# Norm pass and one quantiser step on ScalarE, and another group order in the last head pair

## What was changed

The last pass of both norms goes from VectorE (subtract, then multiply) to ScalarE (one activation with a scale and a bias for each row), for which VectorE makes the negative mean and GpSimd multiplies it by the root. The quantiser's step `max(b, 1) * HALF_MAGIC` goes to ScalarE as `relu(HALF_MAGIC * b - HALF_MAGIC)`, and the two steps behind it put the constant back with a scalar operand, so VectorE has seven steps, of which it waits for ScalarE ahead of the sixth. The last pair takes its groups in the order 0, 1, 4, 2, 5, 3, 6, 7. The step table has new durations and dependencies, so the orders are laid out anew.

```diff
-QSTEPS = 8
-ORDER = [4, 0, 5, 1, 6, 2, 7, 3]
+QSTEPS = 7
+ORDERS_OF_PAIRS = [[4, 0, 5, 1, 6, 2, 7, 3]] * LAST + [[0, 1, 4, 2, 5, 3, 6, 7]]
+LAST_ORDER = ORDERS_OF_PAIRS[LAST]
...
-    big = [877, 179, 424, 908, 526, 642, 1046, 962]
-    small = [414, 175, 248, 440, 533, 603, 507, 508]
+    big = [880, 180, 430, 900, 525, 900, 900]
+    small = [414, 175, 248, 460, 400, 450, 450]
...
-        steps[("ln0a", x)] = Step(v, 1060, [("add", LAST, g)] + old("sum", 3), 6)
-        steps[("rs0", x)] = Step(pl, 300, [("ln0a", x)], 0)
-        steps[("ln0b", x)] = Step(v, 900, [("rs0", x)], 6)
+        steps[("ln0a", x)] = Step(v, 1250, [("add", LAST, g)], 6)
+        steps[("rs0", x)] = Step(pl, 1000, [("ln0a", x)], 0)
+        steps[("ln0b", x)] = Step(a, 900, [("rs0", x)] + old("sum", 3), 1)
...
+            if s == 5:
+                steps[("e0", x)] = Step(a, 390, [last], 0)
+                after.append(("e0", x))
...
-        steps[("fin0", x)] = Step(pl, 1000, [last] + old("turn0", 1), 0)
+        steps[("fin0", x)] = Step(pl, 600, [last] + old("turn0", 1), 0)
...
+            if s == 5:
+                steps[("e1", x)] = Step(a, 760, [last], 0)
+                after.append(("e1", x))
...
-        steps[("fin1", x)] = Step(pl, 2700, [last], 0)
+        steps[("fin1", x)] = Step(pl, 1450, [last], 0)
...
-        steps[("ln1b", x)] = Step(v, 760, [("rs1", x)], 5)
+        steps[("ln1b", x)] = Step(a, 900, [("rs1", x)], 3)
...
                 pool.tensor_tensor(rstd[w][:, g, :], veps[w][:, g, :], neg_half[:, :],
-                                   ALU.pow).then_inc(rstd_ready[w], 1)
+                                   ALU.pow).then_inc(root_ready[w], 1)
+                pool.wait_ge(root_ready[w], x + 1)
+                pool.tensor_tensor(nbias[w][:, g, :], nmean[w][:, g, :], rstd[w][:, g, :],
+                                   ALU.mult).then_inc(rstd_ready[w], 1)
...
+            def above_one(w, q, b):
+
+                act.wait_ge(power_ready[w], q + 1)
+                act.activation(b, b, ACT.Relu, bias=neg_magic[:, 0:1], scale=HALF_MAGIC).then_inc(magic_ready[w], 1)
+
+            def norm_apply(w, x, g):
...
+                for t in range(GT):
+                    ins = act.activation(dst[:, t, :], src[:, t, :], ACT.Identity, bias=nbias[w][:, g, t:t + 1],
+                                         scale=rstd[w][:, g, t:t + 1])
+                ins.then_inc(normed[w], 1)
...
-                    ins = dve.tensor_scalar(b, b, 1.0, HALF_MAGIC, ALU.max, ALU.mult)
-                elif st == 6:
-                    ins = dve.tensor_tensor(a, a, b, ALU.add)
+                    dve.wait_ge(magic_ready[w], q + 1)
+                    ins = dve.scalar_tensor_tensor(out=a, in0=b, scalar=HALF_MAGIC, in1=a, op0=ALU.add, op1=ALU.add)
                 else:
-                    dve.tensor_tensor(a, a, b, ALU.subtract).then_inc(on_grid[w], 1)
+                    dve.scalar_tensor_tensor(out=a, in0=a, scalar=HALF_MAGIC, in1=b, op0=ALU.subtract,
+                                             op1=ALU.subtract).then_inc(on_grid[w], 1)
...
+                dve.tensor_scalar(nmean[w][:, g, :], mv[w][:, g, :, 0], -1.0, None, ALU.mult)
                 dve.tensor_scalar(veps[w][:, g, :], mv[w][:, g, :, 1], EPS, None, ALU.add).then_inc(var_ready[w], 1)
-
-            def norm_apply(w, x, g):
...
-                for t in range(GT):
-                    ins = dve.tensor_scalar(dst[:, t, :], src[:, t, :], mv[w][:, g, t, 0:1],
-                                            rstd[w][:, g, t:t + 1], ALU.subtract, ALU.mult)
-                ins.then_inc(normed[w], 1)
```

More of the change, by code:

```diff
@@ L37 @@
 BELOW_ONE = 1.0 - 2.0 ** -23
-QSTEPS = 8
-ORDER = [4, 0, 5, 1, 6, 2, 7, 3]
+QSTEPS = 7
+ORDERS_OF_PAIRS = [[4, 0, 5, 1, 6, 2, 7, 3]] * LAST + [[0, 1, 4, 2, 5, 3, 6, 7]]
+LAST_ORDER = ORDERS_OF_PAIRS[LAST]
+SEQUENCE = [(p, g) for p in range(PAIRS) for g in ORDERS_OF_PAIRS[p]]
+PLACE = {pg: n for n, pg in enumerate(SEQUENCE)}
 PROJECTIONS = [("q", 0), ("k", 0), ("q", 1), ("k", 1)]
 MAX_RUN = 6
+BUFFER = {0: 0, 1: 1, 2: 0, 3: 1, 4: 2, 5: 3, 6: 2, 7: 3}
 def n_chunks(g):
@@ L74, in turned_cols @@
     return 2 * GQ if j <= GT * g else GQ
[L77 to L82, removed]
+RUN_KEYS = [(p, g, k) for p, g in SEQUENCE for k in range(len(runs(g)))]
+RUN_NUMBER = {key: n for n, key in enumerate(RUN_KEYS)}
 @dataclass
@@ L102, in feed_forward_steps @@
     v, a, pl, pe = ("DVE",), ("ACT",), ("POOL",), ("PE",)
-    big = [877, 179, 424, 908, 526, 642, 1046, 962]
-    small = [414, 175, 248, 440, 533, 603, 507, 508]
-    for x, g in enumerate(ORDER):
+    big = [880, 180, 430, 900, 525, 900, 900]
+    small = [414, 175, 248, 460, 400, 450, 450]
+    for x, g in enumerate(LAST_ORDER):
         def old(name, d, *rest):
             return [(name, x - d) + rest] if x >= d else []
-        steps[("ln0a", x)] = Step(v, 1060, [("add", LAST, g)] + old("sum", 3), 6)
-        steps[("rs0", x)] = Step(pl, 300, [("ln0a", x)], 0)
-        steps[("ln0b", x)] = Step(v, 900, [("rs0", x)], 6)
+        steps[("ln0a", x)] = Step(v, 1250, [("add", LAST, g)], 6)
+        steps[("rs0", x)] = Step(pl, 1000, [("ln0a", x)], 0)
+        steps[("ln0b", x)] = Step(a, 900, [("rs0", x)] + old("sum", 3), 1)
         last = ("ln0b", x)
         for s in range(QSTEPS):
-            steps[("q0", x, s)] = Step(v, small[s], [last] + (old("fin0", 1) if s == 1 else old("q0", 1, QSTEPS - 1)), 6)
+            after = [last] + (old("fin0", 1) if s == 1 else old("q0", 1, QSTEPS - 1))
+            if s == 5:
+                steps[("e0", x)] = Step(a, 390, [last], 0)
+                after.append(("e0", x))
+            steps[("q0", x, s)] = Step(v, small[s], after, 6)
             last = ("q0", x, s)
-        steps[("fin0", x)] = Step(pl, 1000, [last] + old("turn0", 1), 0)
+        steps[("fin0", x)] = Step(pl, 600, [last] + old("turn0", 1), 0)
         steps[("turn0", x)] = Step(pe, 300, [("fin0", x)] + old("up", 2, 1), 0, (("tc0", x),), "full")
-        steps[("tc0", x)] = Step(a, 300, [("turn0", x)], 3)
+        steps[("tc0", x)] = Step(a, 380, [("turn0", x)], 1)
         for t in range(GT):
@@ L120, in feed_forward_steps @@
                                        0, (("silu", x, t), ("prod", x, t)), "full")
-            steps[("silu", x, t)] = Step(a, 380, [("up", x, t)], 0)
+            steps[("silu", x, t)] = Step(a, 460, [("up", x, t)], 0)
             steps[("prod", x, t)] = Step(v, 520, [("silu", x, t)] + ([("prod", x, 0)] if t else []), 0)
@@ L124, in feed_forward_steps @@
         for s in range(QSTEPS):
-            steps[("q1", x, s)] = Step(v, big[s], [last] + (old("fin1", 1) if s == 1 else old("q1", 1, QSTEPS - 1)), 4)
+            after = [last] + (old("fin1", 1) if s == 1 else old("q1", 1, QSTEPS - 1))
+            if s == 5:
+                steps[("e1", x)] = Step(a, 760, [last], 0)
+                after.append(("e1", x))
+            steps[("q1", x, s)] = Step(v, big[s], after, 4)
             last = ("q1", x, s)
-        steps[("fin1", x)] = Step(pl, 2700, [last], 0)
+        steps[("fin1", x)] = Step(pl, 1450, [last], 0)
         for t in range(GT):
@@ L130, in feed_forward_steps @@
                                           0, (("tc1", x, t),), "full")
-            steps[("tc1", x, t)] = Step(a, 520, [("turn1", x, t)], 3)
+            steps[("tc1", x, t)] = Step(a, 640, [("turn1", x, t)], 1)
         steps[("down", x)] = Step(pe, 700, [("tc1", x, 0), ("tc1", x, 1)], 0, (("sum", x),), "full")
-        steps[("sum", x)] = Step(v, 420, [("down", x)], 0)
-        steps[("ln1a", x)] = Step(v, 1060, [("sum", x)], 5)
-        steps[("rs1", x)] = Step(pl, 300, [("ln1a", x)], 0)
-        steps[("ln1b", x)] = Step(v, 760, [("rs1", x)], 5)
+        steps[("sum", x)] = Step(v, 420, [("down", x)] + old("ln1b", 2), 0)
+        steps[("ln1a", x)] = Step(v, 1250, [("sum", x)], 5)
+        steps[("rs1", x)] = Step(pl, 1000, [("ln1a", x)], 0)
+        steps[("ln1b", x)] = Step(a, 900, [("rs1", x)], 3)
 def both(*it):
@@ L143, in group_before, with run_before @@
 def group_before(p, g):
[L145 to L152, removed]
+    for q, b in reversed(SEQUENCE[:PLACE[(p, g)]]):
+        if BUFFER[b] == BUFFER[g]:
+            return q, b
+    return None
+def run_before(key):
+    n = RUN_NUMBER[key] - BUFFERS
+    return RUN_KEYS[n] if n >= 0 else None
 def attention_steps(steps):
@@ L172, in attention_steps @@
                 steps[("vcopy", p, s, h)] = Step(either, 560, [("V", p, s)], 1)
-        for g in ORDER:
+        for g in ORDERS_OF_PAIRS[p]:
             nc = n_chunks(g)
@@ L204, in attention_steps @@
                 last_scale = it
-        for x, g in enumerate(ORDER):
+        for g in ORDERS_OF_PAIRS[p]:
             for k in range(len(runs(g))):
-                number = p * RUNS + RUN_NUMBER[(g, k)]
                 for u, js in enumerate(turns(g, k)):
                     after = follow(last_t) + [("scale", p, g, js[-1] // 4)]
-                    if run_before(number):
```

(102 more changed lines are left out.)

## The program it belongs to

```python
def _layernorm(x, axis=-1, eps=1e-05):
    m = jnp.mean(x, axis=axis, keepdims=True)
    v = jnp.var(x, axis=axis, keepdims=True)
    return (x - m) / jnp.sqrt(v + eps)

def fp4_quant_dequant(x):                     # blocks of 16 along the last dim
    scale = jnp.max(jnp.abs(xb), axis=-1, keepdims=True) / 6.0
    scale = jnp.maximum(scale, jnp.float32(1e-12))
    xn = xb / scale
    idx = jnp.searchsorted(_MID, jnp.abs(xn))
    q = _GRID[idx] * jnp.sign(xn) * scale     # grid 0, .5, 1, 1.5, 2, 3, 4, 6

x = _layernorm(x + attention(x))              # 16 heads of 64, causal softmax
h = silu(fp4_linear(x, w_gate)) * fp4_linear(x, w_up)     # width 352
x = _layernorm(x + fp4_linear(h, w_down))
```

## Where the time went without the edit

| what | before |
|---|---|
| median of 3 runs | 978.3 us (976.39 to 978.69) |
| profiled execution, its span | 976.15 us, 974.3 us |
| busy, whole span: PE, DVE, ACT, POOL | 868.7, 732.7, 636.8, 421.4 us |
| busy in 820 to 860 us: PE, DVE, ACT | 38.08, 37.88, 29.87 of 40 us |
| busy in 880 to 900 us: PE, DVE, ACT | 6.84, 17.11, 2.37 of 20 us |
| busy in 940 to 960 us: PE, DVE, ACT | 7.77, 13.90, 2.37 of 20 us |

### Its profile

How to read it: one execution, slowest core, us unless ns; L and a number is a source line. 1 busy time by engine, 2 the same in 40 slices (tenths; PEclk the granted TensorE clock), 3 DMA queues, 4 the chain that set the end, 5 groups by cost and what they waited for, 6 DMA issues and landing times.

```text
span 974.3 us, 25097 instructions
## 1 busy us (share of the span) xinstructions
PE 868.7 (89%) x9993; PEld 547.0 (56%) x9993; DVE 732.7 (75%) x1623; ACT 636.8 (65%) x1804; POOL 421.4 (43%) x687
## 2 busy tenths in 40 slices
PE   6799999999999999999999999999999999993634
PEld 3466566555665565556665665556555665662423
DVE  3857777876688777877787768867887789988784
ACT  4857676876688667776777768756786678741110
POOL 1165454435343634563454434353446345532121
PEclk9989999999999999999999999999999999997776
DMA  3000000000000000000000000000000000000000
GB/s 87 3 2 2 7 2 7 2 2 7 7 2 1 7 7 2 3 6 2 7 2 1 8 8 2 1 7 7 1 2 2 5 2 2 2 7 11 6 11 11
DMA packets 10113, 6.44 MB, mean 7 GB/s; under 512 B 784, under 2 KB 10000, under 8 KB 10000
## 3 DMA queue, kind: packets, MB, share of 16 engines
q1 hardware_dynamic: 9088, 4.31, 1.6%
q10 hardware_dynamic: 912, 0.54, 0.2%
HBM read 3.75 MB, written 1.05 MB: 5 GB/s over the span
## 4 chain that ended last, share of the span: by engine, by line
PE 83%; DVE 7%; issue 4%; ACT 3%; POOL 2%; DMA 1%; POOLq 0%; SPq 0%; DVEq 0%
PE y_ps L893 25%; PE bank L849 24%; PE bank L874 16%; PE bank L826 6%; PE bank L907 3%; PE bank L836 3%; PE bank L957 2%; ACT probs L593 2%; PE bank L975 2%; DVE negmax L667 2%; DVE turned L660 1%; PE bank L965 1%; POOL x_lat L555 1%; POOL probs L545 1%; DMA resid<-in_L_attn_x_dram 1%
## 5 line engine op out<-in xcount | busy, mean ns | idle before, releaser
L545 POOL TENSOR_SCALAR probs<-probs,scales 128x512 f32<-128x512 f32 (+3 forms) x640 | 389.4, 634 | 428.1 <-DVE scales L696 421.4
L593 ACT ACTIVATE probs<-bank,negmax 128x512 f32<-128x512 f32 (+3 forms) x640 | 393.7, 629 | 31.9 <-DVE negmax L667 26.5
L667 DVE TENSOR_REDUCE negmax<-bank 128x1 f32<-128x512 f32 (+3 forms) x640 | 353.4, 601 | 62.9 <-PE bank L857 43.1
L849 PE MATMUL bank<-kT,qT 64*128 64x512 f32 (+3 forms) x1280 | 306.6, 560 | 10.5 <-ACT probs L593 5.8
L893 PE MATMUL y_ps<-turned,v 128*64 128x256 f32 (+1 forms) x2304 | 256.5, 371 | 0.8 <-DVE turned L660 0.4
L660 DVE COPY turned<-bank 128x512 f32<-128x512 f32 (+1 forms) x288 | 185.5, 655 | 66.7 <-PE bank L874 65.5
L874 PEld LDWEIGHTS bank<-ident,probs 64*128 64x128 f32 x4352 | 168.8, 141 | 115.3 <-issue 105.4
L579 ACT COPY turned<-bank 128x512 f32<-128x512 f32 (+1 forms) x288 | 158.5, 565 | 109.3 <-PE bank L874 106.8
L874 PE MATMUL bank<-ident,probs 64*128 64x64 f32 x4352 | 192.7, 228 | 30.4 <-issue 25.7
L893 PEld LDWEIGHTS y_ps<-turned,v 128*64 128x64 f32 x2304 | 158.6, 137 | 100.0 <-issue 30.3
L593 ACT ACTIVATION_READ_ACCUMULATOR probs<-bank,negmax 128x1 f32 x640 | 133.1, 208 | 0.0
(11 more groups left out here) (93 smaller groups left out, 559.5 us busy)
## 6 DMA issues: line engine op xcount, KB each, us to landing
resid<-in_L_attn_x_dram SPq DMA_DIRECT2D x2, 512.0 KB, 5.2
out_dram<-ffn SPq DMA_DIRECT2D x8, 128.0 KB, 1.8
w_qp<-in_L_attn_w_q_dram SPq DMA_DIRECT2D x8, 64.0 KB, 1.9
w_kp<-in_L_attn_w_kv_up_dram SPq DMA_DIRECT2D x8, 64.0 KB, 2.0
w_vp<-in_L_attn_w_kv_up_dram SPq DMA_DIRECT2D x8, 64.0 KB, 2.0
w_op<-in_L_attn_w_out_dram SPq DMA_DIRECT2D x8, 64.0 KB, 1.7
probs<-in_L_ffn_w_down_dram ACTq DMA_DIRECT2D x1, 176.0 KB, 5.9
probs<-in_L_ffn_w_gate_dram ACTq DMA_DIRECT2D x1, 128.0 KB, 3.9
```

Source lines behind the costliest of these rows:

```text
L545: pool.tensor_scalar(row, row, scales[:, g, t, h, c:c + 1], 1.0, ALU.mult, ALU.mult).then_inc(rows_scaled, 1)
L593: act.activation(probs_of[g][:, t, h, a:a + m], banks[bank_of(use, h)][:, 0:m], ACT.Exp, bias=negmax[:, g, t, h, c:c + 1], scale=1.0, accu ...
L667: dve.tensor_reduce(negmax[:, g, t, h, c:c + 1], banks[bank_of(use, h)][:, 0:m], AX.X, ALU.max, negate=True).then_inc(max_ready, 1)
L849: ins = pe.matmul(into[h][:, 0:m], qT[rows, i * P:(i + 1) * P], kT[rows, a:a + m], start=True, stop=not end)
```

## On the chip

| what | before | after |
|---|---|---|
| median of 20 runs | 976.83 us (975.77 to 978.69) | 975.37 us (973.99 to 977.50) |
| profiled execution: span | 974.3 us | 975.1 us |
| first probabilities x values, start | 56.8 us | 69.3 us |
| end of attention (start of the copy of the last y) | 871.7 us | 904.5 us |
| from there to the end | 102.6 us | 70.6 us |

A forecast was written before the change was run, and what follows sets the result against it. The prediction took the run of some six feed-forward groups behind the last pair of heads as the bound. It took 12 us for the shorter period and 8 us for the order off 978 us: 958 us, range 941 to 975.

The forecast's parts named there:

- from a full engine to an idle one: Feed-forward tail behind the last pair: VectorE works 15.35 of 20 us, ScalarE only 3.29, so work moves to ScalarE.
- About 2 us less of VectorE per group: Tail groups: VectorE gives up 2.6 us of norm and quantiser steps, gets two small negations, about 2.0 us net.
- the period of a group: Feed-forward tail: one group each 15.1 us was to fall to about 13 us, 6 x 2 = 12 us.
- The mechanism: Tail: the next group's small quantiser ends earlier, so TensorE takes the next up-projection ahead; period about 13 us.
- the forecast 13: Feed-forward tail: the period of a group, 15.1 us before, expected at about 13 us.
- Short groups first in the last pair: Last pair: one more group done under attention, 13 us off the tail for about 5 us longer attention, 8 net.
- The rival of the forecast: Tail and last pair: period stays, clipped lines cost 2.4 us, order and table switches stretch attention 5 us: 986 us; slower 0.11.

## Looking back

### Why the prediction missed

**The main cause.** The change as a whole gains about 13 us in the feed-forward work of the last pair and loses most of it in the first 39 us of the kernel. The function that quantises activations also quantises the feed-forward weights at the start, and there the step moved to ScalarE stands in ScalarE's program behind eight copies of projections. VectorE waits 12.48 us for a step that it did itself in 0.56 us, TensorE waits 5.58 and 2.71 us for the weights that it has to transpose, and attention starts at 69.3 us instead of 56.8. With the weights' step alone put back on VectorE it starts at 58.6 us and the kernel took 964.7 us, ratio 0.9861 (0.9839 to 0.9884); with that step alone moved, in the kernel before, 986.7 us, 1.0088 (1.0068 to 1.0108).

**Point by point.**

- The forecast moved work "from a full engine to an idle one". True for the tail, where ScalarE worked 3.29 of 20 us, and false for the head. This is the step that failed: the sum had only the last pair and the stretch behind it, and the head at nothing, without asking where else the changed function is called. It is worth 9 to 12 us: 8.7 us where that step alone was moved in the kernel before, and a ratio of 0.9861 instead of 0.9984 where it was put back in the changed kernel. The whole diff showed the place (`above_one(2, 0, w_magic)` stands behind the loop of projection copies), and so does the trace before: ScalarE's copies run there until 22.7 us, the weights' quantiser from 8.9 to 19.3 us.
- About 2 us less of VectorE per group were to let TensorE take the next up-projection ahead, and the period of a group to fall by 2 us, 12 us in six. The size holds: with the moved work in the old order of groups and the weights' step on VectorE the kernel took 965.1 us, ratio 0.9867 (0.9844 to 0.9890), 13 us faster. VectorE works 16.6 us less than before over the eight groups in the changed kernel with the weights' step put back, 2.1 us each. GpSimd's products that end the last six large quantisers start at almost the same time as before and end earlier, on average every 13.3 us (884.11 to 950.69) instead of every 15.8 (883.30 to 962.18).
- The mechanism holds in part. Before, TensorE's up-projection (L957) follows the down-projection (L975) of the group ahead:

```profile
884.83 1.51 PE L965 MATMUL bank<-ident,x_lat 128*128 128x128 f32 x6 [8.24 <-POOL x_lat L555]
886.31 0.66 PE L950 MATMUL bank<-ident,x_lat 128*128 128x128 f32 x2
887.06 2.25 PE L975 MATMUL bank<-wd_T,ffn 128*128 128x128 f32 x12
889.14 2.53 PE L957 MATMUL bank<-wgu_T,ffn 128*128 128x352 f32 x8
```

  After the change it stands in one place between the transposes (L1005) and the down-projection (L1015), as forecast; at 942.77 us it still follows the down-projection. So the period is uneven, 8.5 to 18.4 us in the kernel with the old order, and that its average comes to the forecast 13 is partly luck. No run separates the shorter work of VectorE from the new durations in the step table, from which the orders were laid out (for GpSimd's product 1450 instead of 2700 ns), nor the norm pass from the quantiser's step: which of them made the 13 us stays open.

```profile
918.08 1.51 PE L1005 MATMUL bank<-ident,x_lat 128*128 128x128 f32 x6 [2.47 <-POOL x_lat L578]
919.38 3.36 PE L997 MATMUL bank<-wgu_T,ffn 128*128 128x352 f32 x8
922.58 1.50 PE L1015 MATMUL bank<-wd_T,ffn 128*128 128x128 f32 x12
```

- The forecast left attention as it was for the moved work. In the kernel with the old order the tail is 24 us shorter and attention 11.4 us longer (826.3 against 814.9 us): part of the feed-forward work went under attention, and half of what the tail lost came back there.
- Short groups first in the last pair were to take 13 us off the tail for 5 us of longer attention, 8 us net. This term was mis-sized; it is nothing. In the kernel before, the new order alone gave 0.9998 (0.9987 to 1.0008): 10.3 us off the tail and 9.8 us on attention. On top of the moved work, with the weights' step on VectorE, the times are 964.7 us with the new order and 965.1 us with the old.
- Why attention pays so much is read from the trace, not settled by a run. From 746 us to the end of attention TensorE is idle 7.0 us of 125.7 before; after, from 758.5 us as it starts 12.5 us later, 16.2 us of 146.0. The feed-forward matmuls there grew from 10 to 17 us. The two make 16 of the 20 us by which attention is longer. The forecast had counted VectorE's load there and left out that TensorE, busy 38.08 of 40 us from 820 to 860 us, was full as well. After the change TensorE's longest waits in that stretch are for exponentials (4.9 us in all) and for GpSimd's scaling of probabilities (4.4 us).
- The rival of the forecast had the period of the tail unchanged, and attention stretched by 5 us through the new order and switches between Exp and Silu. The tail is 32 us shorter; attention did stretch, by 20 us, but the switches are a small part of it. There are six table loads of 1.28 us under the last pair's attention against three before, and with Silu left out in the kernel that has the weights' step on VectorE, and with it all of these loads, attention was 2.4 us shorter and the time fell by 2.3 us, with overlapping intervals.

In sum: 13 us gained by the moved work and its new orders, nothing by the order of groups, 9 to 12 us lost at the head; 1.5 us are left.

The Trainium skill, "TensorE: Matmul & The Clock Gate", section "Architectural detail: the array is 16× 32×32, not 1× 128×128", says of the queues of ScalarE and VectorE: "ACT/DVE are strict FIFO". The trace agrees: the clipped line's input was ready at 12.0 us, ScalarE had gaps of 0.63 to 1.87 us between its copies, and the line, which stands behind them, still started at 23.52 us. An earlier place in ScalarE's program was not tried.

### What to carry to other kernels

When a diff changes a helper, list every call of it and look at each place in the trace: here one step went to ScalarE both in the tail, where that engine was mostly idle, and at the head, where it stood behind a queue of copies and made VectorE wait 12.48 us for what it had done in 0.56. Work moved to another engine gets a place in that engine's fixed order of steps, so its price is the time until its turn, not its own duration. And before counting tail work as hidden under another stage, check every engine that it needs there, not only the one that was relieved: with the old order of groups, 24 us left the tail and 11.4 came back as longer attention.

### What the hardware showed

A late start cost more than the wait itself. TensorE, which before had only 0.61 us of idle between the projections and the values, now idled 5.58 and 2.71 us. From 28 to 33 us, behind the first of these waits, its granted clock was 0.50 of full speed, the lower of its levels of 1.2 and 2.4 GHz; during the 64 matmuls of the values it was a mean of 0.65, where it had been 1.00 before, and they took 5.62 us instead of 3.71. The timeline of TensorE, after:

```profile
28.07 1.44 PE L960 MATMUL bank<-ident,probs 128*128 128x128 f32 x6 [5.58 <-POOL probs L578]
32.22 0.90 PE L965 MATMUL bank<-ident,probs 128*128 128x128 f32 x3 [2.71 <-POOL probs L578]
33.05 5.62 PE L876 MATMUL bank<-w_vp,x_lat 128*64 128x128 f32 x64
```

and before:

```profile
23.27 3.71 PE L836 MATMUL bank<-w_vp,x_lat 128*64 128x128 f32 x64 [0.61 <-ACT wgu_T L650]
```

With the weights' step alone put back on VectorE:

```profile
24.18 3.71 PE L877 MATMUL bank<-w_vp,x_lat 128*64 128x128 f32 x64 [0.61 <-ACT wgu_T L697]
```

So of the 10.7 us by which putting that step back brings attention forward (69.3 to 58.6 us), 8.9 are the wait (33.05 against 24.18) and 1.9 the slower clock behind it. The kernel before starts the values another 0.9 us earlier, because its first projections took 3.81 us instead of 4.72. That lies ahead of the wait and is not the moved step's doing: with the step put back they took 4.81 us.

A change of ScalarE's table costs 1.28 us and nothing visible around it: in the timeline of ScalarE, after, the copy ahead of the load ends at 861.21 us and the exponential starts 0.01 us after the load's end.

```profile
860.62 0.59 ACT L602 COPY turned<-bank 128x512 f32<-128x512 f32 x1 [1.38 <-PE bank L914]
861.23 1.28 ACT L616 ACT_TABLE_LOAD   x1
862.52 0.69 ACT L616 ACTIVATE probs<-bank,negmax 128x512 f32<-128x512 f32 x1
```

The Trainium skill, "ScalarE: Activation LUTs", section "What ACT_TABLE_LOAD costs", gives 1283 ns for the load, which the trace confirms, and a further 1380 ns of drain, which these lines do not show; here the measured 1.28 us holds.
